# A graph network's on-chip sort with key and weight interleaved: additions of 49 rows of 256 numbers, split products, one DMA per list

### Which function is being tuned?

```python
def _sage_conv(x, src, dst, W_proj, b_proj, W_l, b_l, W_r):
    xp = jax.nn.relu(x @ W_proj + b_proj)
    msg_sum = jax.ops.segment_sum(xp[src], dst, num_segments=n)
    cnt = jax.ops.segment_sum(jnp.ones_like(dst, dtype=x.dtype), dst, num_segments=n)
    aggr = msg_sum / jnp.maximum(cnt, 1.0)[:, None]
    out = aggr @ W_l + b_l + x @ W_r
    return out / jnp.maximum(norm(out), EPS)
...
# attention: edges are grouped by src here, messages come from dst
z = s_self[:, src] + s_neigh[:, dst]
e = jnp.where(z > 0, z, 0.2 * z) * edge_weight[None, :]
alpha = segment_softmax(e, src)
out = segment_sum(alpha[:, None] * feats[dst], src) + bias
...
h = relu(layernorm(x)); x = x + sage2(relu(sage1(h)))
h = relu(layernorm(x)); x = x + relu(attention(h))
```

### What does the change do?

In the DRAM lists the key and the weight of a slot, which stood in two separate halves, now stand next to each other. An addition writes one row of 256 numbers per tile (49 rows) in place of 98 rows of 128, and the attention reads a list with one DMA into 18 partitions in place of two into 36. `sort_rows` writes keys and weights side by side on 49 partitions with two sets of 13 products, one for each value, in place of one set of 13 with 98 columns of weights. ScalarE's copy interleaves the two. `bucket` makes one bfloat16 copy of the member counts in place of two. `exchange_raw` transposes a list by two strided transposes in place of one. `raw` grows to 256 numbers per slot of the ring, and `bt` and `zero_row` now lie in it.

```diff
@@ -110,7 +110,7 @@
 
 
     slots_d = nc.dram_tensor("slots_d", [2 * SLOTS + VT * P], f32).ap()
-    slot_rows = slots_d.rearrange("(n a) -> n a", a=1)
+    slot_rows = slots_d.rearrange("(n v) -> n v", v=2)
 
 
     ident = sb("ident", [P, P])
@@ -255,7 +255,8 @@
     minus, above = sb("minus", [P, 3 * COUNTED_BY]), sb("above", [P, 3 * COUNTED_BY])
     mm_f = sb("mm_f", [GROUPS, 2])
     dg = sb("dg", [GROUPS, 2, GROUPS])
-    bt = sb("bt", [P, 4, GROUPS])
+    raw = sb("raw", [P, RING, 2 * P])
+    bt = raw[:, 1, :].rearrange("p (a g) -> p a g", a=4)
     flag = sb("flag", [P, 6])
     abc = sb("abc", [P, 2, D])
     tri = sb("tri", [P, VT])
@@ -495,15 +496,11 @@
             link(dve.tensor_scalar(late[:, :], iota_row[:, 0:ASTEPS], rnd[:, 1:2], None, ALU.is_ge))
             dve.wait_ge(S1["tri"], 16)
             link(dve.tensor_copy(part_f[:, :], part_i[:, :]))
-            link(dve.scalar_tensor_tensor(out=region[:, 0:1], in0=second[0:VT, :], scalar=-float(TILES),
-                                          in1=part_f[0:VT, :], op0=ALU.mult, op1=ALU.add))
-            link(dve.tensor_scalar(trash[:, :], part_f[0:VT, :], float(P), float(2 * SLOTS), ALU.mult, ALU.add))
-            link(dve.scalar_tensor_tensor(out=region[:, 1:2], in0=region[:, 0:1], scalar=float(2 * P),
+            link(dve.tensor_scalar(trash[:, :], part_f[0:TILES, :], float(P), float(SLOTS), ALU.mult, ALU.add))
+            link(dve.scalar_tensor_tensor(out=region[:, 0:1], in0=part_f[0:TILES, :], scalar=float(2 * P),
                                           in1=trash[:, :], op0=ALU.mult, op1=ALU.subtract))
-            link(dve.scalar_tensor_tensor(out=region[:, 2:3], in0=second[0:VT, :], scalar=float(SLOTS),
-                                          in1=region[:, 1:2], op0=ALU.mult, op1=ALU.add))
-            link(dve.scalar_tensor_tensor(out=slot0[:, :], in0=rnd[0:VT, 0:1], scalar=float(AE),
-                                          in1=region[:, 2:3], op0=ALU.mult, op1=ALU.add))
+            link(dve.scalar_tensor_tensor(out=slot0[:, :], in0=rnd[0:TILES, 0:1], scalar=float(AE),
+                                          in1=region[:, 0:1], op0=ALU.mult, op1=ALU.add))
             dve.wait_ge(S1["bases"], 1)
             link(dve.tensor_tensor(late[:, :], psum[7][:, 0:ASTEPS], late[:, :], ALU.add))
             link(dve.tensor_copy(identb[:, :], ident[:, :]))
@@ -613,14 +610,14 @@
     member = unused[:, 3584:3904].bitcast(bf16)[:, 0:CHUNKS * TILES].rearrange("p (k t) -> p k t", t=TILES)
     alike = unused[:, 3904:3904 + CHUNKS * CHUNKS].rearrange("p (k l) -> p k l", l=CHUNKS)
     before = unused[:, 4080:4080 + CHUNKS * CHUNKS].rearrange("p (k l) -> p k l", l=CHUNKS)
-    members = sb("members", [P, 2, VT], bf16)
+    members = sb("members", [P, 2, TILES + 1], bf16)
     ones_bb = sb("ones_bb", [P, P], bf16)
     numbers = psum[3][:, 0:P]
     key, weight = psum[3][:, P:P + CHUNKS], psum[3][:, P + CHUNKS:P + 2 * CHUNKS]
     member_n = sb("member_n", [P, TILES])
     same_before, rank, slot = sb("same_before", [P, CHUNKS]), sb("rank", [P, CHUNKS]), sb("slot", [P, CHUNKS])
-    has, run = sb("has", [VT, 1]), sb("run", [VT, 2])
-    at = sb("at", [VT, 1])
+    has, run = sb("has", [TILES, 1]), sb("run", [TILES, 2])
+    at = sb("at", [TILES, 1])
     pearlier, psorted = psum[6], psum[7]
 
     def kept(e, value):
@@ -767,7 +764,7 @@
                     wait_here(sp, S["dst"][j], (rounds + loads) * 16)
                 if last:
                     for j in range(RING):
-                        sp.wait_ge(S3["rec"][j], 32)
+                        sp.wait_ge(S3["rec"][j], 16)
 
             @block.vector
             def _(dve):
@@ -809,9 +806,7 @@
                     dve.tensor_reduce(member_n[:, :], member[:, :, :].rearrange("p k t -> p t k"), axis=AX.X, op=ALU.add
                                       ).then_inc(S4["member_n"], 1)
                     dve.wait_ge(S4["member_n"], nth)
-                    for v in range(2):
-                        ins = dve.tensor_copy(members[:, j, v * TILES:(v + 1) * TILES], member_n[:, :])
-                    ins.then_inc(S4["member_sum"], 1)
+                    dve.tensor_copy(members[:, j, 0:TILES], member_n[:, :]).then_inc(S4["member_sum"], 1)
                     dve.wait_ge(S4["alike"], nth)
                     dve.tensor_tensor(before[:, :, :], alike[:, :, :], lower[:, :, :], ALU.mult).then_inc(S4["before"], 1)
                     dve.tensor_copy(weight, edges[:, j, 2, :].bitcast(f32))
@@ -825,22 +820,22 @@
                 def place(j, g, nth, half, free):
 
                     passed = passed_by[:, bass.ds(g, 1)]
-                    counted = pearlier[0:VT, P:P + 1]
+                    counted = pearlier[0:TILES, P:P + 1]
                     dve.wait_ge(S4["earlier"], nth)
                     dve.tensor_tensor(picked[:, :, :], member[:, :, :],
                                       pearlier[:, 0:TILES].unsqueeze(1).to_broadcast([P, CHUNKS, TILES]),
                                       ALU.mult).then_inc(S4["picked"], 1)
                     if j:
-                        dve.tensor_scalar(has[:, :], counted, passed_by[0:VT, bass.ds(g, 1)], None, ALU.is_gt
+                        dve.tensor_scalar(has[:, :], counted, passed_by[0:TILES, bass.ds(g, 1)], None, ALU.is_gt
                                           ).then_inc(S4["has"], 1)
-                        dve.tensor_scalar(run[:, 1:2], run[:, 0:1], keep_run[0:VT, bass.ds(g, 1)], None, ALU.mult
+                        dve.tensor_scalar(run[:, 1:2], run[:, 0:1], keep_run[0:TILES, bass.ds(g, 1)], None, ALU.mult
                                           ).then_inc(S4["run"], 1)
                     dve.wait_ge(S4["picked"], nth)
                     dve.tensor_reduce(rank[:, :], picked[:, :, :], axis=AX.X, op=ALU.add).then_inc(S4["rank"], 1)
                     if j:
                         dve.wait_ge(S4["run"], half)
                         dve.scalar_tensor_tensor(out=at[:, :], in0=run[:, 1:2], scalar=slot0[:, 0:1],
-                                                 in1=passed_by[0:VT, bass.ds(g, 1)], op0=ALU.add, op1=ALU.add
+                                                 in1=passed_by[0:TILES, bass.ds(g, 1)], op0=ALU.add, op1=ALU.add
                                                  ).then_inc(S4["at"], 1)
                         dve.tensor_tensor(run[:, 0:1], run[:, 1:2], counted, ALU.add)
 
@@ -933,7 +928,8 @@
                 def copy_sorted(done, free):
                     act.wait_ge(GS["slots"], free)
                     act.wait_ge(S4["row_sums"], done)
-                    act.copy(rows_sorted[:, :], psorted[0:VT, 0:P]).then_inc(S4["sorted"], 1)
+                    act.copy(rows_sorted[:, :].rearrange("t (n v) -> t v n", v=2),
+                             psorted[0:TILES, 0:2 * P].rearrange("t (v n) -> t v n", v=2)).then_inc(S4["sorted"], 1)
 
                 if not last:
                     act.sem_inc(S4["sorted"], 1)
@@ -1003,7 +999,7 @@
                     if j:
                         pe.matmul(pearlier[:, 0:TILES], ones_bb[:, :], members[:, 0, 0:TILES], start=False, stop=True)
                         for half in range(2):
-                            ins = pe.matmul(pearlier[0:VT, P:P + 1], members[:, half, :], ones_b[:, :],
+                            ins = pe.matmul(pearlier[0:TILES, P:P + 1], members[:, half, 0:TILES], ones_b[:, :],
                                             start=(half == 0), stop=(half == 1))
                     ins.then_inc(S4["earlier"], 1)
 
@@ -1012,9 +1008,11 @@
                     pe.wait_ge(S4["placed"], done)
                     if not j:
                         pe.wait_ge(S4["sorted"], half)
-                    for k in range(CHUNKS):
-                        ins = pe.matmul(psorted[0:VT, 0:P], valued[:, k, :, :].rearrange("p v t -> p (v t)"),
-                                        slot_is[:, k, :], start=(k == 0 and j == 0), stop=(k == CHUNKS - 1 and j == 1))
+                    for v in range(2):
+                        for k in range(CHUNKS):
+                            ins = pe.matmul(psorted[0:TILES, v * P:(v + 1) * P], valued[:, k, v, :], slot_is[:, k, :],
+                                            start=(k == 0 and v == 0 and j == 0),
+                                            stop=(k == CHUNKS - 1 and v == 1 and j == 1))
                     ins.then_inc(S4["row_sums"], 1)
 
                 if not last:
@@ -1061,7 +1059,6 @@
     release(S1)
     S2b = semaphores("sage2", *SAGE_SEMS)
 
-    raw = sb("raw", [2 * ACHUNKS, RING, P])
     keys, wts = sb("keys", [P, RING, ACHUNKS], i32), sb("wts", [P, RING, ACHUNKS])
     gidx, rel = sb("gidx", [P, RING, ACHUNKS], i32), sb("rel", [P, RING, ACHUNKS], i32)
     digit = sb("digit", [P, RING, 2, ACHUNKS], i32)
@@ -1070,14 +1067,16 @@
 
     def load_rec(sp, s, j):
         first = sp.value_load(slot3_i[0:1, bass.ds(s, 1)], min_val=0, max_val=SLOTS - AE)
```

(28 more changed lines are left out.)

### Where does the old version spend its time?

How to read it: one execution, slowest core, us unless ns; L and a number is a source line. 1 busy time by engine, 2 the same in 40 slices (tenths; PEclk the granted TensorE clock), 3 DMA queues, 4 the chain that set the end, 5 groups by cost and what they waited for, 6 DMA issues and landing times. The chain is left out here.

```text
span 3654.3 us, 58304 instructions
## 1 busy us (share of the span) xinstructions
PE 2682.4 (73%) x15547; PEld 2043.2 (56%) x15547; DVE 2426.3 (66%) x6667; ACT 1297.8 (36%) x4527; POOL 2488.1 (68%) x2616
## 2 busy tenths in 40 slices
PE   4667777777877765666677667755888888888887
PEld 1236666666656654555555555534666666666665
DVE  3467878878778853333333333335999989998997
ACT  5521111111111110111111111113777777777775
POOL 2037777777777757777777777747777777777771
PEclk9789999999999997888888888876999999998998
DMA  4234444444444434555555555534444444444441
GB/s 133 84 113 124 124 126 125 125 124 126 126 124 126 126 95 123 139 136 139 138 137 137 139 137 137 138 89 107 116 118 116 114 114 117 116 117 115 114 118 43
DMA packets 298023, 439.95 MB, mean 120 GB/s; under 512 B 118640, under 2 KB 216190, under 8 KB 297854
## 3 DMA queue, kind: packets, MB, share of 16 engines
q0 software_dynamic: 126560, 337.39, 35.6%
q1 hardware_dynamic: 124382, 65.81, 6.5%
q10 hardware_dynamic: 47040, 36.27, 3.0%
HBM read 381.74 MB, written 57.49 MB: 120 GB/s over the span
## 5 line engine op out<-in xcount | busy, mean ns | idle before, releaser
L697 POOL DMA_INDIRECT G<-msg,idx x1664 | 1580.4, 950 | 587.5 <-issue 543.2
L986 PE MATMUL bank<-G,OH 128*128 128x257 f32 x3328 | 969.1, 437 | 316.9 <-DMA G<-msg,idx 316.7
L1173 POOL DMA_INDIRECT G<-msg,gidx x882 | 834.9, 947 | 337.1 <-issue 263.1
L986 PEld LDWEIGHTS bank<-G,OH 128*128 128x128 f32 x3328 | 690.8, 218 | 453.7 <-DMA G<-msg,idx 332.2
L1296 DVE TENSOR_REDUCE cmax<-bank 128x4 f32<-128x512 f32 x882 | 602.5, 686 | 91.0 <-PE bank L1627 86.0
L1553 ACT ACTIVATE G<-G,pr 128x64 f32<-128x64 f32 x2684 | 651.0, 341 | 0.0
L1640 PE MATMUL bank<-G,OH 128*128 128x260 f32 x1764 | 585.4, 446 | 10.0 <-DVE G L1459 5.6
L1627 PE MATMUL bank<-mixedT,sel 108*128 108x128 bf16 x3528 | 369.0, 235 | 93.3 <-DVE cmax L1296 47.3
L1627 PEld LDWEIGHTS bank<-mixedT,sel 108*128 108x128 bf16 x3528 | 277.6, 105 | 227.9 <-DVE cmax L1296 85.2
L1640 PEld LDWEIGHTS bank<-G,OH 128*128 128x128 f32 x1764 | 329.5, 216 | 41.2 <-ACT G L1553 11.7
L911 DVE TENSOR_TENSOR o<-bank,root 128x256 f32<-128x256 f32 x128 | 54.1, 423 | 428.1 <-PE bank L1047 428.1
(11 more groups left out here) (262 smaller groups left out, 3604.0 us busy)
## 6 DMA issues: line engine op xcount, KB each, us to landing
G<-msg,idx POOLq DMA_INDIRECT x1664
root<-root SPq DMA_DIRECT2D x128, 128.0 KB
xw<-in_x SPq DMA_DIRECT2D x117, 128.0 KB, 2.1
G<-msg,gidx POOLq DMA_INDIRECT x882
msg<-y ACTq DMA_DIRECT2D x64, 130.0 KB
msg<-y ACTq DMA_DIRECT2D x64, 128.0 KB
root<-y ACTq DMA_DIRECT2D x64, 128.0 KB
x<-x1n ACTq DMA_DIRECT2D x64, 128.0 KB
```

What stands on the lines that cost most here:

```text
L697: pool.indirect_dma_start(out=G[:, j, k, 0:D], out_offset=None, in_=msg[0:NODES, :], in_offset=bass.IndirectOffsetOnAxis(ap=idx[:, j, k:k ...
L986: ins = pe.matmul(pagg[j][:, 0:D + 1], OH[:, j, k, :], G[:, j, k, 0:D + 1], start=(k == 0), stop=False)
L1173: pool.indirect_dma_start(out=G[:, j, k, 0:D + HEADS], out_offset=None, in_=msg3[0:NODES, :], in_offset=bass.IndirectOffsetOnAxis(ap=gidx[ ...
```

### How long did it take before?

| | before |
|---|---|
| median of 3 runs | 3659.31 us (3655.08 to 3662.48) |
| profiled execution, its own time | 3656.08 us |
| its span in the profile | 3654.3 us |
| TensorE matmul busy | 2682.4 us (73%) |
| VectorE busy | 2426.3 us (66%) |
| ScalarE busy | 1297.8 us (36%) |
| GpSimd busy | 2488.1 us (68%) |
| first SAGE layer, 300 to 1300 us: TensorE, VectorE, GpSimd busy | 74 to 80%, 79 to 82%, 76% in each 100 us |
| its granted TensorE clock | 0.93 to 0.98 of full speed |

### What was expected?

It took GpSimd's gathers (34.4 us a pair) as the bound, overtaken by a TensorE-VectorE loop of 34.7 to 35.4. That loop's 10 to 32 us and some 3 us for transposes made about +20 us: 3679 us, between 3638 and 3722.

### Did it help?

Run time went up by 1.9%.

The changed kernel takes 3724.19 us (median of 4 runs, 3721.64 to 3725.84) against 3657.19 us before (4 runs, 3653.78 to 3662.48): ratio 1.0187, 95% interval 1.0172 to 1.0203. It is 67 us slower.

A forecast was written before the change was run, and what follows sets the result against it.

The forecast's parts named there:

- the loop through TensorE and VectorE: First SAGE layer: sort, first sum to rank product, product to next sort, 17.7 us a step; costs 10 to 32 us.
- the doubled sort: First SAGE layer, TensorE: 13 products become 26 over the same moving columns, so the sort goes from 3.08 to about 6.2 us.
- the gathers' 34.4 us: First SAGE layer: GpSimd's gathers set the pace, waiting only for their own issue, about 34.4 us a pair of steps.
- one cast less on VectorE: Outside the first SAGE layer's loop: one VectorE cast fewer is off the path, so no time was counted for it.
- The forecast of a slower kernel: Whole kernel: about +20 us, 3679 us, with a chance of 0.58 for slower.
- The slow first sum: First SAGE layer: the sum at 807.31, 2.94 us against 1.57, should shrink with the idle time before it.
- some 3 us for a second small transpose per list: Last stage: a second small transpose for each list may add some 3 us.
- The rival named: First SAGE layer: loop fits under gathers, 49-row addition costs GpSimd half of 1.58 us; 25 us back, 3634 us; faster: 0.20.

### Why the direction was right and the size and the reason were wrong

**The outcome and its main cause.** The change made the kernel 67 us slower, 3724.19 against 3657.19 us, and nearly all of it was lost in the attention, the last stage, which isn't where the sort products were changed. The larger cause is the place of the attention loop in VectorE's instruction stream. The change leaves out six VectorE instructions ahead of that loop (585 before, 579 after), and so it no longer starts where it did. From then on every round of four steps reads five instruction packets of 8192 bytes, where the kernel before reads none, and VectorE stands still for 1.7 to 2.4 us behind the jump back. With six idle memsets put back, the changed kernel took 3690.47 us, 34 above the kernel before; with six instructions taken out of the kernel before and its data layout kept, that one took 3714.09 us, 57 us more than its 3656.78, and 50.6 of the 51.4 us between the profiled runs lay in the attention. So giving the place back returns 33 of the 67 us, and the place alone costs 57 us where the rest is as before. The two parts of the loss don't simply add up; how they overlap was not traced. The ten stalls themselves are 19.5 us in the changed kernel and 17.9 in the one with six instructions fewer. With them the steps that begin with TensorE's granted clock at half for a while went from 14 of 47 to 31 and 28; that these carry the remainder fits the traces, and no run tests it alone.

**The smaller cause.** A list is now brought across by two strided transposes (0.38 us) where one took 0.22. They stand between two of ScalarE's copies, where TensorE and ScalarE wait for each other in turn. With the second transpose left out of the changed kernel with six memsets, it fell from 33.7 to 10.3 us above before, and its attention from 1131.7 to 1113.1 us. With the transpose simply done twice in the kernel before, the median rose by 17 us, but in the one profiled run the attention rose by 2.4 us only, so there the place of the 17 us isn't shown. Both are more than the instruction's own time: 49 lists times 0.16 us are 8 us. When the second transpose was left out, the steps that begin while TensorE's granted clock is at half also fell, from 25 of 47 to 16; that they are the reason is likely and not shown.

**The step that failed: the loop through TensorE and VectorE that was to cost 10 to 32 us.** The prediction took the doubled sort (13 products to 26) for the cost, a pair of steps growing from the gathers' 34.4 us to 34.7 or 35.4. It added the stretches sort, first sum to rank product, and rank product to next sort: 6.2 + 5.9 + 5.6 = 17.7 us a step. The order of the loop was right and its stretches came out a little too long, the sort above all: in the kernel after, two steps in a row take 6.03 + 5.92 + 5.55 = 17.50 us (0.16 of it a wait for gathered rows) and 5.81 + 5.75 + 5.43 = 16.99 us. That is 34.5 us a pair, the pace of the gathers, so the loop just fits under them. The last addition in the layer came 0.7 us later than before (1314.74 against 1314.02). With the products doubled in the kernel before and nothing else changed, the time didn't move: 3657.86 against 3656.78 us, ratio 0.9997 (0.9987 to 1.0007). The reserve was almost all used: in 900 us of this layer the sort's products were busy 145 us longer, and TensorE's wait for gathered rows fell from 103.1 to 2.1 us. The prediction named 34.7 us as possible too and still put the middle of its range above it.

**The step put at nothing: one cast less on VectorE, called off the path.** In VectorE's code the cast stands in four places, and these are four of the six instructions by which the attention loop moved. That move cost 33 to 57 us. The trace of the kernel before had a hint: instruction packets come while the attention's first rounds run and stop at 2618 us, although the loop goes on to 3568 us. So the loop just stayed loaded, and whether it goes on doing so depended on what stands ahead of it.

**Luck.** The forecast of a slower kernel came true by luck. The cost that it was built on is absent, the one that decided wasn't in it, and the small transposes, which it did name, it priced at 3 us.

**What was right.** Splitting the products by value doubles their time (3.08 to 5.88 us): a record of 128 moving columns takes 276 ns on average with 98 columns of weights and 273 with 49. The slow first sum (2.94 us) did shrink to 1.57 with the idle time before it, as was said, and the granted clock of the layer rose from 0.95 to 1.00. The sums' busy time fell with it, from 366.1 to 335.4 us in 900 us, which makes room for the loop.

**The step that was too small: some 3 us for a second small transpose per list.** Its share is 23 us by leaving it out of the changed kernel with six memsets, and 17 us in the median by doing the transpose twice in the kernel before.

**The rival named.** The strongest way to a faster kernel was that the loop fits under the gathers after all and an addition of 49 rows costs GpSimd half as much, for 25 us less. The first half came true, the second didn't: the addition takes 1555 ns of GpSimd where 98 rows took 1575. The number of rows was halved, the bytes stayed the same.

**Open.** Some 10 us of the loss are left; the strided read, the single list DMA and the changed places in SBUF weren't tried one by one. And the packets' blocks are inferred: with sixty idle memsets in place of six the packets came back without the long stall and the time stayed at 3693.62 us, 3 us above the kernel with six. So the packets alone aren't the cost; what goes with it is the stall behind the jump.

### What carries over to other kernels?

When a change adds or removes instructions ahead of a long loop, look at the instruction queue in the steady part of that loop before and after, and at waits of an engine on nothing but its issue right behind the jump back; a few idle instructions ahead of the loop are a cheap test of its place. Price a doubled operation by what it delays, not by its own time: here 2.8 us more of sort a step cost next to nothing, and 0.16 us more of transposes a step cost 17 to 23 us in all. Where a wait will take in the growth, check that it is as long in every step, and look whether the granted clock rises as the idle time goes (here from 0.95 to 1.00). A single profiled run can lie 11 us from the median, so counts read from one are hints, not proof.

### What did the hardware show?

- A loop of 342 VectorE instructions ran 950 us without an instruction packet when 585 instructions stood ahead of it, and with five packets of 8192 bytes in each round when 579 or 639 did. The Trainium skill (Runtime: NRT & Kernel Launch, Instruction fetch mechanics) gives most engines 32 KiB of instruction memory for 512 instructions, refilled in 16 KiB blocks. By its figures 342 instructions are an estimated 21 KiB and would stay if they touch no more than two such blocks. Here the packets were of 8192 bytes, and it hung on the place whether the loop stayed.
- A refetched loop cost little with 639 instructions ahead of it (3 us between six and sixty memsets, waits of VectorE on its issue of 0.7 us at most) and 1.7 to 2.4 us a round on VectorE with 579. Those ten stalls add up to 19.5 us. Behind one of them TensorE was idle for 3.05 us, and its granted clock was then 0.66 over 5 us.
- An addition by indirect DMA cost GpSimd 1.56 to 1.58 us for 49 rows of 256 numbers and for 98 rows of 128 alike.
- Float32 products of 128 moving columns with 98 columns of weights, twice as many, left the same mean record as those with 49: 274 and 273 ns.
